# Loading all x tiles of the first token half at once, with evictions as stages of their own, in a fused recurrent layer and gated FFN

**Trace summary.** One profiled execution on the slowest core, in us unless ns is written; L12 is line 12 of the kernel. 1 busy time (PEld: TensorE's weight loads), 2 busy tenths in 40 slices (PEclk: granted clock), 3 DMA queues, 4 the chain that ended last, 5 costly groups with the idle time before them and its releaser, 6 DMA issues.

```text
span 543.5 us, 8591 instructions; the slowest of 8 cores (538.1 to 543.5 us)
## 1 busy us (share of the span) xinstructions
PE 511.3 (94%) x2736; PEld 243.5 (45%) x2736; DVE 340.9 (63%) x670; ACT 178.1 (33%) x282; POOL 93.1 (17%) x157
## 2 busy tenths in 40 slices
PE   0759999999989989999999999999999999999996
PEld 0444544444544444445555444444444444444442
DVE  4566776665566674565566266676776667967444
ACT  2431445554344321233200244333333343121111
POOL 3222442232322710010000031111111100000000
PEclk9978999999999999999999999999999999999999
DMA  7974999999999968164203274445454420033342
GB/s 186 209 130 55 160 127 146 163 173 152 161 161 168 200 118 192 39 217 138 93 37 87 95 151 78 78 77 80 77 78 79 77 39 2 1 111 104 116 136 77
DMA packets 28075, 62.04 MB, mean 114 GB/s; under 512 B 3135, under 2 KB 3263, under 8 KB 28032
## 3 DMA queue, kind: packets, MB, share of 16 engines
q0 software_dynamic: 18672, 36.19, 43.8%
q1 hardware_dynamic: 9216, 25.17, 14.5%
q10 hardware_dynamic: 144, 0.14, 0.2%
HBM read 89.28 MB, written 8.39 MB: 180 GB/s over the span
## 4 chain that ended last, share of the span: by engine, by line
PE 89%; DMA 4%; DVE 3%; issue 2%; ACT 1%; DVEq 0%; POOL 0%; ACTq 0%; POOLq 0%; SPq 0%
PE bank L378 51%; PE bank L435 15%; PE bank L450 13%; DMA xs<-xtm 4%; PE bank L545 2%; PE bank L564 1%; PE bank L527 1%; PE bank L364 1%; PE bank L513 1%; PE bank L371 1%; PE bank L459 1%; DVE bst L738 1%; DVE bst L739 1%; PE bank L553 1%; PE bank L599 1%
## 5 line engine op out<-in xcount | busy, mean ns | idle before, releaser
L378 PE MATMUL bank<-xs,S_w 128*128 128x512 f16 x552 | 139.8, 379 | 0.0
L378 PE MATMUL bank<-xnT,gu 128*128 128x512 f16 x368 | 94.5, 379 | 3.3 <-DVE S_w L633 3.2
L435 PE MATMUL bank<-wd,hT 128*128 128x512 f16 x384 | 85.5, 379 | 0.0
L378 PEld LDWEIGHTS bank<-xs,S_w 128*128 128x128 f16 x552 | 52.0, 98 | 60.1
L1129 POOL DMA_DIRECT2D gu<-wgu x48 | 26.1, 544 | 260.2 <-PE bank L378 248.1
L933 DVE TENSOR_TENSOR bank<-bank,m 128x512 f32<-128x512 f32 x46 | 32.1, 699 | 50.4 <-PE bank L378 50.4
L435 PEld LDWEIGHTS bank<-wd,hT 128*128 128x128 f16 x384 | 37.2, 98 | 43.6
L378 PEld LDWEIGHTS bank<-xnT,gu 128*128 128x128 f16 x368 | 34.4, 98 | 44.4 <-issue 6.0
L651 DVE SCALAR_TENSOR_TENSOR hT<-bank,sg_all 128x512 f16<-128x512 f32 x69 | 46.5, 688 | 6.1 <-PE bank L378 5.7
L941 DVE TENSOR_TENSOR m<-bank,m 128x512 f32<-128x512 f32 x46 | 31.8, 691 | 26.9 <-PE bank L378 26.2
L378 PE MATMUL bank<-xs,gu 128*128 128x512 f16 x184 | 47.3, 380 | 0.0
(11 more groups left out here) (140 smaller groups left out, 618.0 us busy)
## 6 DMA issues: line engine op xcount, KB each, us to landing
gu<-wgu POOLq DMA_DIRECT2D x96, 256.0 KB, 6.4
xs<-xtm SPq DMA_DIRECT2D x16, 512.0 KB, 6.4
xr<-xtm SPq DMA_DIRECT2D x16, 512.0 KB, 3.9
out<-xr SPq DMA_DIRECT2D x32, 256.0 KB, 2.4
wd<-wdt POOLq DMA_DIRECT2D x24, 256.0 KB, 13.6
xr<-xpfm POOLq DMA_DIRECT2D x8, 512.0 KB, 14.3
wa<-wall POOLq DMA_DIRECT2D x1, 388.0 KB, 9.0
con<-cst ACTq DMA_DIRECT2D x1, 139.0 KB, 6.3
```

The costliest lines, as they stand in the source:

```text
L378: mm = pe.matmul(out=out[:], lhsT=weight(d), rhs=moving(d), start=(start and d == 0), stop=(d == 3), skip_group_check=True)
L435: mm = pe.matmul(out=bank[2 * (i % 2) + dh][:], lhsT=hT[:, hcols(hc, (i % 8) * 128, 128)], rhs=wd[:, hc * 1024 + dh * 512:hc * 1024 + dh * ...
```

**Timings so far.**

- median of 3 runs: 544.37 us
- the profiled execution's own time, its span: 545.02 us, 543.5 us
- spans of the 8 cores: 538.1 to 543.5 us
- TensorE busy: 511.3 us (94%)
- VectorE busy: 340.9 us (63%)
- ScalarE busy: 178.1 us (33%)
- GpSimd busy: 93.1 us (17%)
- DMA moved: 62.04 MB, mean 114 GB/s

**Task.**

```python
xn = _layernorm(x, axis=-1)                    # x: (4, 4096, 1024) f32
# recurrent layer, M = 64, per token t:
q, k, v = xn @ Wq, xn @ Wk, xn @ Wv
gates = sigmoid(xn @ Wg + bg)
S = decay * S + (k_t * g_t)[:, None] * (v_t * g_t)[None, :]
s = (q_t @ S) @ Wo + bo
# FFN, HIDDEN = 3072, int weights times 1/127
h = silu(xn @ wg.T) * (xn @ wu.T)
g = silu(h @ wd.T)
out = x + s * g
```

**Modification.** All eight x tiles of the first half are requested at the very start, by a semaphore each; tiles 4 to 7 go to memory that later holds down weights 16 to 23 (`wd_load` 16 waits until tile 7 is normalized). The copy out of the transposes' bank is a stage of its own (`ev`), which stands later in the list than its `tr`; in the first half tiles 2 and 4, not 0 and 4, are copied by ScalarE, and the transposes 4 to 7 use banks 4 and 5. The stages before the windows are put in another order: the weights of the second block ahead of the combined small weights `wa`, the key/value products (`kvg`) later. The second prefix tile and four down weights are requested before the windows, the rest of the down weights at a spacing of 8/5 positions, not 3/2.

```diff
--- before.py
+++ after.py
@@ -38,21 +38,21 @@
 
 def stage_order():
 
-    order = [("x_load", i) for i in range(NXS)]
-    order += [("decay_0", 0), ("gu_load", 0), ("stats", 0), ("wa_load", 0), ("stats", 1), ("norm", 0),
-              ("x_load", 4), ("gu_load", 1), ("stats", 2), ("norm", 1), ("x_load", 5), ("tr", 0),
-              ("stats", 3), ("norm", 2), ("x_load", 6), ("tr", 1), ("norm", 3), ("x_load", 7),
-              ("decay_1", 0), ("tr", 2), ("tr", 3), ("gu_load", 2)]
-    order += [("kvg", 0), ("plain", 0), ("stats", 4), ("norm", 4), ("h", 0),
-              ("stats", 5), ("gu_load", 3), ("norm", 5), ("stats", 6)]
-    order += [("plain", 1), ("tr", 4), ("kvg", 1), ("norm", 6), ("h", 1), ("stats", 7),
-              ("tr", 5), ("kvg", 2), ("norm", 7), ("tr", 6), ("kvg", 3),
-              ("gu_load", 4), ("tr", 7)]
-    order += [("plain", 2), ("TS_0", 1), ("h", 2), ("kvg", 4), ("px_load", 0)]
-    order += [("plain", 3), ("h", 3), ("TS_1", 1), ("kvg", 5), ("decay_2", 0)]
+    order = [("x_load", i) for i in range(8)]
+    order += [("decay_0", 0), ("gu_load", 0), ("stats", 0), ("stats", 1), ("norm", 0), ("tr", 0),
+              ("gu_load", 1), ("stats", 2), ("norm", 1), ("tr", 1), ("wa_load", 0),
+              ("stats", 3), ("norm", 2), ("ev", 0), ("tr", 2), ("norm", 3), ("ev", 1), ("tr", 3),
+              ("stats", 4), ("ev", 2), ("ev", 3), ("decay_1", 0), ("norm", 4), ("gu_load", 2)]
+    order += [("plain", 0), ("stats", 5), ("norm", 5), ("h", 0), ("tr", 4), ("ev", 4), ("stats", 6),
+              ("kvg", 0), ("norm", 6), ("gu_load", 3), ("tr", 5)]
+    order += [("plain", 1), ("stats", 7), ("ev", 5), ("norm", 7), ("h", 1), ("tr", 6), ("ev", 6),
+              ("kvg", 1), ("tr", 7), ("ev", 7), ("kvg", 2), ("gu_load", 4), ("px_load", 0)]
+    order += [("plain", 2), ("TS_0", 1), ("h", 2), ("kvg", 3), ("px_load", 1)]
+    order += [("plain", 3), ("h", 3), ("TS_1", 1), ("kvg", 4), ("kvg", 5), ("wd_load", 0), ("wd_load", 1),
+              ("decay_2", 0), ("wd_load", 2), ("wd_load", 3)]
 
     slots = [[] for _ in range(4 * NPAIR)]
-    slots[4] = [("kvg", 6), ("px_load", 1), ("cw", 0)]
+    slots[4] = [("kvg", 6), ("cw", 0)]
     slots[5] = [("kvg", 7)]
     slots[7] = [("gates_0", 0)]
     slots[9] = [("gates_1", 0)]
@@ -76,20 +76,20 @@
             slots[43 + k].append(("recur", k - 1))
     for pos in range(4, 4 * NPAIR):
         order.append(("win", pos))
-        order += [("wd_load", n) for n in range(NHC) if 6 + n * 3 // 2 == pos]
+        order += [("wd_load", n) for n in range(4, NHC) if 8 + (n - 4) * 8 // 5 == pos]
         order += slots[pos]
     order += [("x_load", 8 + i) for i in range(NXS)]
 
-    between = [[("recur", 4)], [("norm", 8), ("stats", 9), ("recur", 5), ("tr", 8)],
-               [("norm", 10), ("x_load", 14), ("stats", 11), ("recur", 6), ("tr", 10)],
-               [("norm", 12), ("stats", 13), ("recur", 7), ("tr", 12)],
-               [("norm", 14), ("stats", 15), ("tr", 14), ("kvg", 9)],
+    between = [[("recur", 4)], [("norm", 8), ("stats", 9), ("recur", 5), ("tr", 8), ("ev", 8)],
+               [("norm", 10), ("x_load", 14), ("stats", 11), ("recur", 6), ("tr", 10), ("ev", 10)],
+               [("norm", 12), ("stats", 13), ("recur", 7), ("tr", 12), ("ev", 12)],
+               [("norm", 14), ("stats", 15), ("tr", 14), ("ev", 14), ("kvg", 9)],
                [("kvg", 11), ("kvg", 12), ("TS_0", 12)], [("kvg", 14), ("TS_1", 12)], [("qkT", 8)]]
     behind = [[("score", 5), ("mask", 5), ("stats", 8)],
-              [("norm", 9), ("x_load", 12), ("x_load", 13), ("stats", 10), ("score", 6), ("mask", 6), ("tr", 9)],
-              [("norm", 11), ("x_load", 15), ("stats", 12), ("score", 7), ("mask", 7), ("tr", 11)],
-              [("norm", 13), ("stats", 14), ("tr", 13), ("kvg", 8)],
-              [("norm", 15), ("tr", 15), ("kvg", 10)], [("kvg", 13)], [("kvg", 15)], [("qkT", 9)]]
+              [("norm", 9), ("x_load", 12), ("x_load", 13), ("stats", 10), ("score", 6), ("mask", 6), ("tr", 9), ("ev", 9)],
+              [("norm", 11), ("x_load", 15), ("stats", 12), ("score", 7), ("mask", 7), ("tr", 11), ("ev", 11)],
+              [("norm", 13), ("stats", 14), ("tr", 13), ("ev", 13), ("kvg", 8)],
+              [("norm", 15), ("tr", 15), ("ev", 15), ("kvg", 10)], [("kvg", 13)], [("kvg", 15)], [("qkT", 9)]]
     for i in range(HCH):
         if i >= 2:
             order.append(("res_load", i))
@@ -204,7 +204,7 @@
         ld_const = sem("ld_const")
         ld_wa = sem("ld_wa")
         ld_wo = sem("ld_wo")
-        ld_x = [sem(f"ld_x{i}") for i in range(NXS)]
+        ld_x = [sem(f"ld_x{i}") for i in range(8)]
         ld_xp = [sem(f"ld_xp{i}") for i in range(2)]
         ld_gate = [sem(f"ld_gate{i}") for i in range(NGU)]
         ld_up = [sem(f"ld_up{i}") for i in range(NGU)]
@@ -280,8 +280,17 @@
         pool_prs = sem("pool_prs")
         pool_pe = sem("pool_pe")
 
+        def x_tile(i):
+
+            if 4 <= i < 8:
+                return wd[:, (i + 4) * 2048:(i + 5) * 2048].bitcast(F32)
+            return xs[i % NXS][:]
+
+        def x_landed(i):
+            return (ld_x[i], 16) if i < 8 else (ld_x[i % NXS], 16 * (i // NXS))
+
         def xnT_by_act(i):
-            return i % 4 == 0
+            return i in (2, 4, 8, 12)
 
         def xnT_done(i):
 
@@ -298,13 +307,13 @@
             return sem_of[stage], i + 1
 
         side_bank, side_free, at = {}, {}, [None, None]
-        for n, unit in enumerate(u for u in order if u[0] in SIDE and not (u[0] == "tr" and u[1] < 4)):
+        for n, unit in enumerate(u for u in order if u[0] in SIDE and not (u[0] == "tr" and u[1] < 8)):
             side_bank[unit] = bank[6 + n % 2]
             if at[n % 2]:
                 side_free[unit] = read_out(*at[n % 2])
             at[n % 2] = unit
-        for i in range(4):
-            side_bank["tr", i] = bank[2 + i]
+        for i in range(8):
+            side_bank["tr", i] = bank[2 + i if i < 4 else 4 + i % 2]
 
         def gu_loads(idx):
             return 16 * (idx // NGU + 1)
@@ -355,7 +364,7 @@
                 if nh == 0:
                     pe.wait_ge(ld_gate[hc % NGU], gu_loads(hc))
                 if hc == 0:
-                    pe.wait_ge(*xnT_done(nh * 4))
+                    pe.wait_ge(*xnT_done((2, 4)[nh]))
                     pe.wait_ge(*xnT_done(nh * 4 + 3))
                 if k >= 3:
                     pe.wait_ge(act_silu, k - 2)
@@ -522,6 +531,8 @@
                     pe.wait_ge(*side_free[stage, i])
 
                 if stage == "tr":
+                    if 4 <= i < 8:
+                        pe.wait_ge(*xnT_done(i - 2))
                     pe.wait_ge(act_norm, i + 1)
                     for dc in range(NDC):
                         mm = pe.transpose(out=ps.bitcast(F16)[:, dc * 128:(dc + 1) * 128],
@@ -734,10 +745,10 @@
                 ps = side_bank.get((stage, i))
 
                 if stage == "stats":
-                    v.wait_ge(ld_x[i % NXS], 16 * (i // NXS + 1))
-                    v.bn_stats(out=bst[i % 2][:, 0:6], in_=xs[i % NXS][:, 0:512])
+                    v.wait_ge(*x_landed(i))
+                    v.bn_stats(out=bst[i % 2][:, 0:6], in_=x_tile(i)[:, 0:512])
                     v.bn_stats(out=bst[i % 2][:, 6:12],
-                               in_=xs[i % NXS][:, 512:1024]).then_inc(dve_bst, 1)
+                               in_=x_tile(i)[:, 512:1024]).then_inc(dve_bst, 1)
                     v.wait_ge(dve_bst, i + 1)
                     v.bn_aggr(out=mv[:, 2 * i:2 * i + 2], in_=bst[i % 2][:]).then_inc(dve_mv, 1)
                     v.wait_ge(dve_mv, i + 1)
@@ -750,10 +761,10 @@
                                            in1=rs[:, i:i + 1], op0=OP.mult,
                                            op1=OP.mult).then_inc(dve_nb, 1)
 
-                elif stage == "tr" and not xnT_by_act(i):
+                elif stage == "ev" and not xnT_by_act(i):
                     v.wait_ge(pe_tr, i + 1)
                     v.tensor_copy(out=bass.AP(xnT, (i % 8) * 128, [[NDC * NH, 128], [NH, NDC], [1, 128]]),
-                                  in_=ps.bitcast(F16)[:]).then_inc(dve_xnT, 1)
+                                  in_=side_bank["tr", i].bitcast(F16)[:]).then_inc(dve_xnT, 1)
 
                 elif stage == "decay_1":
                     v.wait_ge(pool_dec, 1)
@@ -1042,13 +1053,13 @@
                     s.wait_ge(dve_nb, i + 1)
                     if i >= 2:
                         s.wait_ge(pe_tr, i - 1)
-                    s.activation(out=xnt[i % 2], in_=xs[i % NXS][:], func=AF.Identity,
+                    s.activation(out=xnt[i % 2], in_=x_tile(i), func=AF.Identity,
                                  scale=rs[:, i:i + 1], bias=nb[:, i:i + 1]).then_inc(act_norm, 1)
 
-                elif stage == "tr" and xnT_by_act(i):
+                elif stage == "ev" and xnT_by_act(i):
                     s.wait_ge(pe_tr, i + 1)
```

(9 more changed lines are left out.)

**After the run.** Faster: a run takes 0.66% less time than it did.

The changed kernel took 540.32 us in the median of four runs (540.19 to 540.37), the kernel before 544.22 us in the median of four; the ratio is 0.9934, interval 0.9915 to 0.9954. One of those four executions of the kernel before ran slow, at 638.8 us, and such executions are left out of every ratio. The gain is 3.9 us, or 3.6 us by the ratio: inside the range, and half of the 7.2 us that the point of the forecast meant. The profiled execution took 540.19 us, its slowest core spans 538.6 us.

The account below looks back on a forecast made before the run. TensorE was taken as held before the windows by waits for normalized tiles, behind late x tiles, and busy almost throughout afterwards. The sum was 544.4 - 7.3 - 0.7 + 1 = 537.4 us; predicted 537 us, range 532 to 541.5.

Parts of the forecast that it names:

- the point of the forecast: Whole kernel: 537 us predicted, from the sum 544.4 - 7.3 - 0.7 + 1 = 537.4 us.
- The failed step: Before the windows: VectorE finishes last statistics near 30 us; 4 us later the product needing all the half starts.
- first product that needs the whole half: Before the windows: starts near 34.5 instead of 41.79 us, 7.3 us earlier.
- from there to the windows: From that product to the windows, 10.1 us before: about 1.5 us saved if the clock holds, counted as 0.7.
- waits for the third and fourth blocks' weights: Before the windows: weights of the third and fourth column come just in time, costing 1 us.
- behind the start of the windows: After the windows begin: TensorE almost throughout busy; reordered down and prefix weights not needed soon, counted as nothing.
- That the gain is what the start of the windows comes forward: Windows begin at 51.88 us; the gain is the number of microseconds by which this start comes forward.
- That 15.0 us of waiting for normalized tiles stand before the windows: Before the windows: TensorE waits mostly for normalized tiles, 15.0 us; the chain holds 14.83 us waiting for x tiles.
- That tiles 4 to 7 arrive between 15 and 27 us: Start of the kernel: with all eight x tiles requested at 1 us, tiles 4 to 7 arrive between 15 and 27 us.
- The way to a slower time that the forecast named: Weights share DMA with eight x tiles, first products 8 us late; prefix and down loads stall first windows: 548 us.
- That the clock would not fall again on the way to the windows: TensorE clock, 0.76 and 0.72 from 30 to 50 us before: if no new fall, about 1.5 us saved, 0.7 counted.
- That the early x tiles bring the gain: Before the windows: requesting all eight x tiles at 1 us brings the product needing all the half 7.3 us earlier.

**Why the forecast direction was right and its size twice too large.**

**Main cause.** The change takes away a wait for x tiles and makes one for weights. Eight x tiles requested at once share the DMA engines with the weights that GpSimd requests: between 12 and 20 us these weights moved 0.56 MB where they had moved 1.05 MB, the engines being full in both cases. The change also put the small combined weights `wa` behind the second block's weights. On the slowest core `wa` was requested 4.4 us later than before (14.4 against 10.0 us) and took 7.3 us longer from request to landing (16.3 against 9.0 us), so it was there at 30.7 us in place of 19.0 us. The first key/value product, which reads it, stood ahead of the second block's products in the list and held TensorE for 3.9 us, and VectorE for 3.3 us. With nothing changed but the request for `wa` moved ahead of the second block's weights, the kernel took 0.9843 of the time of the kernel before (0.981 to 0.9876); the change as it was made took 0.9934, and 0.9935 when it was run again on another chip; neither of its intervals reaches down to 0.9876. So the place of this one request cost 0.9% or 5 us, more than the 3.6 us by which the forecast gain was missed. With the load left in place and the key/value product moved behind the last eviction instead, the kernel took 0.9879 (0.9858 to 0.9901).

The Trainium skill says on the page "DMA: Bandwidth & Descriptors", section "Issuing engines are not separate DMA queues", that requests of different engines end on the same 16 DMA engines and interleave. The trace agrees: 46.4% of the engines' time went to the weights and 55.7% to the x tiles, where it had been 84.7% and 19.0%.

**The failed step.** The forecast let the last statistics be over near 30 us and, 4 us behind them, the first product that needs the whole half start at 34.5 instead of 41.79 us: 7.3 us earlier. It started at 40.62 us, 1.2 us earlier. The statistics began at 32.97 us, with their tile there since 27 us, and were over at 34.8 us, since on VectorE they stood behind the eviction of the key/value product that waited for `wa`. The path that ended last ran beside them: the second block's products stood behind the same key/value product, began at 32.98 us and ended near 38 us, and their gating and the last evictions came behind. With `wa` requested earlier the statistics were over at 30.4 us and the product started at 34.44 us on the slowest core, as the forecast had it. What it had wrong was that no other load would land later in place of the x tiles.

The sum, term by term, on the slowest cores (the windows are the products of the paired blocks, which fill the rest of the half behind the two plain blocks):

| term | forecast | measured |
|---|---|---|
| first product that needs the whole half | 7.3 us earlier | 1.2 us earlier (41.79 to 40.62 us) |
| from there to the windows | 0.7 us shorter | 1.15 us shorter (10.09 to 8.94 us) |
| waits for the third and fourth blocks' weights | 1 us | none on any core |
| behind the start of the windows | nothing | 2.6 us shorter |

Point by point:

- **That the gain is what the start of the windows comes forward: right, and incomplete.** On the slowest core the start moved from 51.88 to 49.56 us, 2.3 us; in the mean of the cores 3.8 us. Another 2.6 us came behind it (491.6 to 489.0 us), of which 2.0 us are waits for weight sums (3.2 to 1.2 us). The forecast counted nothing there. The cause is open, and the 2.6 us may be chance: in a second profile of the changed kernel the stretch took 489.0 to 491.8 us over the cores, with waits for weight sums of 1.2 to 3.5 us, and with the old order of the down weights 489.1 to 491.6 us. That the time fell inside the forecast range owes something to this luck, since the term that the forecast was built on brought 1.2 us and not 7.3 us.
- **That 15.0 us of waiting for normalized tiles stand before the windows: misread.** 12.7 us of them are the one wait before the first tile, at the start of the kernel. The change leaves it: the first transpose began at 12.70 us before and at 12.34 us after.
- **That tiles 4 to 7 arrive between 15 and 27 us: right.** The last of them was requested at 5.6 us and the longest took 21.5 us, so all were there by 27.1 us; tile 4 was read at 17.16 us without a wait.
- **That weights cost 1 us, those of the third and fourth blocks: the wrong load.** No product waited for these. The sum took the bytes as unchanged and asked only when the x tiles land; it did not ask which load lands later in their place. The waits for `wa` were 1.3 to 3.9 us on the cores. The way to a slower time that the forecast named did see the weights share the engines with eight x tiles, but with first products 8 us late; they began at 20.36 us, and at 20.45 us before.
- **That the clock would not fall again on the way to the windows: right for that stretch, but it fell one product earlier.** From 40 to 50 us the slowest core had 1.00, where the kernel before had 0.72, and the eight matmuls of the first product that needs the whole half took 1.89 us for 3.57 us. But from 30 to 40 us the granted clock was 0.71, between its levels of 1.2 and 2.4 GHz, after TensorE had worked 6.64 of the 10 us before, and eight matmuls of the second block took 3.32 us. Four cores had such a fall, after waits for `wa` of 3.2 to 3.9 us, and they are the four whose windows began last (47.07 to 49.56 us). On the other four the same eight matmuls took 1.89 us; their waits were 1.3 to 3.9 us, so the length of the wait alone does not decide, and what does is open. With `wa` requested earlier the slowest core had 1.00 from 20 to 50 us.
- **That the early x tiles bring the gain: wrong as the change stands.** Alone, with the old order of stages, they made the kernel slower (1.0076, 1.0056 to 1.0096), since `wa` then landed at 25.5 us and its product came first. The new order with the x tiles requested as before gave 0.9923 (0.9894 to 0.9953), the same as both together within the intervals. That run has a wait of its own: the new order puts an eviction behind the statistics of tile 4, and a product waited 7.8 us for it. With the early tiles and `wa` requested first the kernel took 0.9843; what the late tiles would give with `wa` first was not run, so how much of that is the early tiles' is not shown.

**What to carry to other kernels.**

When loads are moved forward and the DMA engines are already full, ask which transfer lands later in exchange, and who stands behind it in every engine's list: the bytes are the same, the wait moves. A small load whose first reader stands early belongs ahead of larger ones that are read later; here 388 KB in the wrong place cost 0.9%, more than the 0.7% that the change had gained. Before a wait is counted as something to be won, look whether one part of it is the start of the kernel. Read the start of the limiting stage on every core, since the slowest sets the time.

**What was not expected of the hardware.**

Requesting four more x tiles of 512 KB at the start lengthened the transfer of `wa` from 9.0 us (8.6 to 10.6 over the cores) to 15.3 us (15.0 to 17.4) with the request in the same place in the list of stages. From 12 to 20 us the slowest core's engines moved 247 GB/s in the changed kernel and 200 GB/s before: the x tiles moved more bytes for their share of the engines' time (1.42 MB for 55.7%, the weights 0.56 MB for 46.4%), and the weights lost almost half of their share.
